# Softmax sums of windowed attention: from accumulated row sums on VectorE and ScalarE to a second set of matmuls and one wide reciprocal

## The chip, the cores and the metric

One NeuronCore of a Trainium2 chip runs the whole program. The metric is the device time of one execution in microseconds (us). The kernel before takes 2319.67 us, the median of three runs (2319.2 to 2320.96). The engines are called as in the profile: PE is TensorE (matmuls), PEld its weight loads, DVE is VectorE, ACT is ScalarE, POOL is GpSimd, SP is SyncE.

## The reference

The model has two layers, each an attention and a feed-forward part with an adaptive layer norm ahead and a gated residual behind. Layer 0 has windowed attention and a mixture of experts, layer 1 has sliding-window attention and a dense feed-forward part with a Walsh-Hadamard transform. The change touches layer 1's attention alone:

```python
q = (x @ Wq + bq); kv = (x @ Wkv + bkv)          # 16 heads of 32, 4 key/value heads; RoPE on q and k
for qs in range(0, S, 128):                        # S = 2048 rows, chunks of 128
    # keys: the 16 first ones ("meta") and those of a window of 128
    scores = jnp.einsum('bhqd,bhkd->bhqk', q_c, k_c) * scale
    scores = jnp.where(allowed, scores, -jnp.inf)
    attn = jax.nn.softmax(scores, axis=-1)
    chunks.append(jnp.einsum('bhqk,bhkd->bhqd', attn, v_c))
return y @ Wo + bo
```

Softmax divides the exponentials by their sum over the keys. The kernel multiplies the unnormalised exponentials with v and divides the product; how it comes by the divisor is what changes.

## The kernel before

The program is a row of phases with a barrier between them: modulation vectors, layer 0's attention and routing, the experts, a short phase, layer 1's attention (this one), the dense feed-forward part. In the attention phase the 2048 rows are 16 tiles of 128 partitions. A turn works on seven tiles at once: `schedule` calls `turn(g, y, p, f, s, a, w)` for m from -4 to 17 on every engine, with g=m+4 (gather of the expert outputs), y=m+3 (their weighted sum into x_res and the statistics of the norm), p=m+2 (normalised h, q and k/v projections, rotation), f=m+1 (transposed q and k), s=m (scores, maxima, exponentials), a=m-1 (transposed probabilities, product with v), w=m-2 (division, output projection, residual). A letter outside 0 to 15 is None and its work is left out. Each engine does its own list in the written order; semaphores make one wait for another.

A turn's order on the engines, with the lines:

- GpSimd: the power -1/2 for the norm (L1457), h times and plus the modulation (L1418, L1461), x_res plus the bias for w (L1465), a gather of the expert rows 0 to 2 of tile g (L1446; ahead of it L1423 and a wait until VectorE has added the rows that the buffers held), rotation of q (L1418, L1438; waits for q, L1767), gather of rows 3 and 4, rotation of k, gather of rows 5 to 7.
- VectorE: h (L1742), output tile times 1/sum (L1748), maxima of the first four heads with the masked scores (L1701, L1705), copies of k (L1758), adds of the rows 0 to 2 (L1723), q plus bias (L1767), the sums for tile a (L1713, L1715, L1717), maxima, adds of the rows 3 and 4, k and v plus bias (L1779, L1781), maxima, residual for w (L1787), adds 5 to 7, maxima, statistics (L1730 to L1734).
- ScalarE: copies between PSUM and SBUF, and the exponentials (L1494), each with `accum_out` giving the row's sum `esum` over the window's keys.
- TensorE: scores (L1555), transposes of h (L1578), of q (L1585), of the probabilities in four parts (L1565; the first part waits for `o_out`, since it overwrites the banks of the output and of the sums), q projection (L1599), k/v projection (L1608), output projection (L1619), transposes of the meta probabilities (L1631) and of the 16 reciprocals a row (L1633), of k (L1640), and at the end the product with v: L1646 spreads the 16 reciprocals with `sel` over the 128 partitions into bank `b_r`, L1649 multiplies the window's keys, L1653 the meta keys.

So before the change a row's sum is made in parts: `esum` by ScalarE, the sum over the 16 meta keys by VectorE, their sum and reciprocal (128x16) by VectorE, a transpose and a spreading matmul on TensorE, and two copies on ScalarE (`rT` L1526, `rb` L1509). The buffers `h`, `st1` and the eight row buffers `yg` are single, so the next turn's use waits for this turn's reader.

## Time and profile before

| | before |
|---|---|
| median of three runs | 2319.67 us |
| the profiled execution | 2319.2 us |
| its span | 2317.4 us |
| PE busy | 2024.0 us (87%) |
| DVE busy | 1094.4 us (47%) |
| ACT busy | 742.8 us (32%) |
| POOL busy | 725.2 us (31%) |
| mean granted clock of TensorE | 0.934 |

The span is the time from the first to the last recorded instruction. A busy time is the sum of an engine's instructions. The granted clock is a share of full speed. The attention phase of layer 1 lies between about 1215 and 1727 us of the span. In a timeline a row gives the start, the duration, the engine, the line, the operation with its operands (out<-in, partitions x elements), how many instructions were merged (x), and in brackets the idle time ahead and what ended it.

### The profile page before, as it was taken

The page shows a single profiled execution, that of the slowest core. Times are in us where ns is not written, and L with a number is a line of the kernel's source. Part 1 is how long each engine was busy: PE and PEld are TensorE (multiplying, and loading weights), DVE is VectorE, ACT ScalarE, POOL GpSimd, SP SyncE. Part 2 cuts the span into 40 slices and gives each one's busy share as a digit, 9 for nine tenths or more (in the row PEclk, how much of TensorE's full clock was granted, in tenths as well). Part 3 has the DMA queues.
Part 4 walks back from the last instruction along what each step waited for, and adds up shares of the span by engine and source line. Part 5 has one row for each costly group of instructions (what it writes and reads, how often), then busy time and mean ns, then how long its engine had stood idle before and what let it go on. Part 6 is the DMA issues. An engine that isn't in the chain of part 4 may idle for free. (4 is left out here: it accounts for less than half of the span.)

```text
span 2317.4 us, 38481 instructions
## 1 busy us (share of the span) xinstructions
PE 2024.0 (87%) x11149; PEld 1332.2 (57%) x11150; DVE 1094.4 (47%) x2952; ACT 742.8 (32%) x1743; POOL 725.2 (31%) x1163
## 2 busy tenths in 40 slices
PE   4799867999999999999972588888867999999998
PEld 2667534555555555555531255555535878878787
DVE  2467667555553222222214677777734444443432
ACT  0233226222222222222210255555642333222322
POOL 0243311222333333333226677777402101011000
PEclk8899879999999999999985679999997999999999
DMA  7556632565555556656625322222011112121210
GB/s 243 181 206 222 229 116 67 184 214 178 190 183 198 193 188 213 214 195 197 215 95 147 88 76 76 81 81 85 6 47 37 64 58 80 64 81 63 73 64 28
DMA packets 122554, 302.32 MB, mean 130 GB/s; under 512 B 24912, under 2 KB 28624, under 8 KB 122320
## 3 DMA queue, kind: packets, MB, share of 16 engines
q1 hardware_dynamic: 73424, 179.04, 22.6%
q0 software_dynamic: 23040, 75.52, 11.4%
q10 hardware_dynamic: 25984, 46.38, 5.4%
q8 instruction: 63, 1.03, 0.2%
q14 instruction: 43, 0.35, 0.0%
HBM read 216.47 MB, written 83.36 MB: 129 GB/s over the span
## 5 line engine op out<-in xcount | busy, mean ns | idle before, releaser
L1166 PE MATMUL bank<-arena 128*128 x1272 | 445.3, 493 | 10.1 <-issue 9.0
L1166 PEld LDWEIGHTS bank<-arena 128*128 128x128 f32 x1272 | 229.6, 190 | 147.1 <-issue 16.5
L1183 PE MATMUL bank<-arena 96*128 x632 | 297.5, 593 | 0.2 <-issue 0.2
L1287 DVE TENSOR_TENSOR arena<-bank,mod 128x512 f32<-128x512 f32 x158 | 109.3, 692 | 215.0 <-PE bank L1183 215.0
L1904 PE MATMUL bank<-x_hi,w_hi 128*128 128x512 f32 x512 | 200.8, 392 | 6.0 <-DVE x_lo L2037 6.0
L1904 PE MATMUL bank<-x_hi,w_lo 128*128 128x512 f32 x512 | 199.4, 389 | 0.0
L1904 PE MATMUL bank<-x_lo,w_hi 128*128 128x512 f32 x512 | 199.2, 389 | 0.0
L1282 DVE TENSOR_TENSOR arena<-arena,bank 128x192 f32<-128x192 f32 x159 | 56.3, 354 | 300.4 <-ACT arena L1204 300.0
L1199 ACT COPY arena<-bank 96x256 f32<-96x256 f32 x158 | 58.2, 368 | 423.9 <-issue 221.8
L1145 POOL DMA_INDIRECT arena<-h_moe,arena x160 | 158.4, 990 | 75.1 <-issue 72.8
L1144 POOL TENSOR_TENSOR arena<-neg_half 128x1 f32<-128x1 f32 x160 | 31.3, 196 | 460.8 <-PE bank L1175 460.7
L2117 DVE SCALAR_TENSOR_TENSOR ffn_arena<-bank,ffn_arena,mod 128x512 f32<-128x512 f32 x64 | 48.1, 751 | 221.4 <-PE bank L1904 174.7
L1183 PEld LDWEIGHTS bank<-arena 96*128 96x128 f32 x632 | 107.3, 190 | 76.3 <-issue 76.3
L1494 ACT ACTIVATE arena<-arena 128x256 f32<-128x256 f32 x256 | 127.0, 499 | 28.1 <-DVE arena L1701 27.8
L1446 POOL DMA_INDIRECT route_hot<-y_moe,pos_u x128 | 123.5, 965 | 32.1 <-issue 27.7
L1723 DVE SCALAR_TENSOR_TENSOR x_res<-route_hot,route_w,x_res 128x512 f32<-128x512 f32 x128 | 115.0, 898 | 25.6 <-DMA route_hot<-y_moe,pos_u 17.0
L1578 PE MATMUL bank<-ident,down_scale 128*128 128x128 f32 x64 | 15.5, 387 | 123.0 <-POOL down_scale L1461 123.0
L1885 POOL TENSOR_TENSOR ffn_arena<-ffn_arena,neg_half 128x1 f32<-128x1 f32 x16 | 8.8, 548 | 359.6 <-DVE ffn_arena L2051 359.6
L1175 PEld LDWEIGHTS bank<-ident,arena 128*128 128x128 f32 x640 | 80.2, 141 | 58.8 <-issue 28.6
L1904 PEld LDWEIGHTS bank<-x_hi,w_hi 128*128 128x128 f32 x512 | 96.1, 188 | 28.7 <-issue 4.8
L1904 PEld LDWEIGHTS bank<-x_hi,w_lo 128*128 128x128 f32 x512 | 96.1, 188 | 20.1
L1904 PEld LDWEIGHTS bank<-x_lo,w_hi 128*128 128x128 f32 x512 | 96.2, 188 | 19.6
(326 smaller groups left out, 3734.7 us busy)
## 6 DMA issues: line engine op xcount, KB each, us to landing
arena<-in_moe_up SPq DMA_DIRECT2D x64, 768.0 KB, 5.0
y_moe<-arena ACTq DMA_DIRECT2D x158, 256.0 KB, 3.0
y_moe<-mod SPq DMA_DIRECT2D x32, 1024.0 KB, 6.7
ffn_arena<-in_ffn_up SPq DMA_DIRECT2D x64, 512.0 KB, 3.2
arena<-in_moe_down SPq DMA_DIRECT2D x64, 384.0 KB, 5.9
arena<-in_L_wmod SPq DMA_DIRECT2D x12, 1024.0 KB, 10.7
x_res<-in_L_attn_x SPq DMA_DIRECT2D x1, 4096.0 KB, 18.0
h_moe<-arena SPq DMA_DIRECT2D x16, 256.0 KB, 6.9
```

The source lines that it names most:

```text
L1145: nc.gpsimd.indirect_dma_start(out=xg[:, b], out_offset=None, in_=h_moe, in_offset=bass.IndirectOffsetOnAxis(ap=st_tok[:, b], axis=0)).the ...
L1166: mm = nc.tensor.matmul(psum[2 + b][:, 0:2 * FI], xgT[:, b, k], up_ring[:, bass.ds((e % RING) * UPW + k * 2 * FI, 2 * FI)], start=(k == 0) ...
L1175: mm = nc.tensor.transpose(psum[b][:, k * P:(k + 1) * P], xg[:, b, k * P:(k + 1) * P], ident[:])
L1183: mm = nc.tensor.matmul(psum[6 + b][:], hiddenT[:, b, n], down_ring[:, bass.ds((e % RING) * DOWNW + n * C, C)], start=(n == 0), stop=(n == 1))
L1199: nc.scalar.copy(hiddenT[:, b], psum[4 + b][0:FH, 0:2 * P].rearrange("p (n q) -> p n q", n=2)).then_inc(hT_out, 1)
L1282: nc.vector.tensor_tensor(hidden[:, b], gate_act[:, b], psum[2 + b][:, FI:2 * FI], ALU.mult).then_inc(hidden_done, 1)
L1287: nc.vector.tensor_tensor(y[:, b], psum[6 + b][:], mod[:, 0, 5], ALU.mult).then_inc(y_out, 1)
L1446: nc.gpsimd.indirect_dma_start(out=yg[:, j], out_offset=None, in_=y_moe, in_offset=bass.IndirectOffsetOnAxis(ap=pos_u[:, t, j:j + 1], axis ...
L1494: nc.scalar.activation(some, some, ACT.Exp, bias=nmx[:, t % 2, n:n + 1], scale=-1.0, accum_out=esum[:, t % 2, n:n + 1]).then_inc(exp_done, 1)
L1723: nc.vector.scalar_tensor_tensor(x_res[:, t], yg[:, j], route_w[:, t, j:j + 1], x_res[:, t], ALU.mult, ALU.add).then_inc(y_sum, 1)
L1904: mm = nc.tensor.matmul(bank, x, y, start=(n == 0), stop=(n == len(passes) - 1))
L2117: nc.vector.scalar_tensor_tensor(inner, up_bank[:], scales[:, 1, f:f + 1], gate_act[:, b], ALU.mult, ALU.mult).then_inc(inner_done, 1)
```

## The change

The sum over the keys is now a matmul. `ones_f` (128x32 of ones) takes the place of v in the local product, and `meta_sum` (ones in the rows of a head's meta keys) that of `v_meta`, so that a second bank, `b_sum`, holds for every output element its divisor, already spread over the 32 partitions of a head group. VectorE takes the reciprocal of the whole 128x512 bank and multiplies. The accumulated sums, the function `sums`, the transpose of the reciprocals, the spreading matmul, `sel`, and the copies into `rT` and `rb` go. Apart from that, VectorE adds the expert rows 5 to 7 ahead of the residual for w and not behind it.

```diff
             v_meta = cv(2, HP, 2, HD)
+            meta_sum = cv(HP, 2, HD)
+            ones_f = cv(HD)
...
-            rb = free[:, C:2 * C]
+            oT, osum = free[:, 0:C].rearrange("p (r n) -> p r n", r=HP), free[:, C:2 * C]
...
                 def exps(t, c):
-                    if t >= 2 and c == 0:
-                        act.wait_ge(r_done, t - 1)
...
-                        nc.scalar.activation(some, some, ACT.Exp, bias=nmx[:, t % 2, n:n + 1], scale=-1.0,
-                                             accum_out=esum[:, t % 2, n:n + 1]).then_inc(exp_done, 1)
+                        nc.scalar.activation(some, some, ACT.Exp, bias=nmx[:, t % 2, n:n + 1], scale=-1.0).then_inc(exp_done, 1)
...
-                        copy(rb, b_r[:]).then_inc(rb_out, 1)
...
-                                copy(rT, bb[0:NHEAD, 2 * P:3 * P]).then_inc(pM_out, 1)
...
-                        pe.wait_ge(r_done, a + 1)
-                        nc.tensor.transpose(bb[0:NHEAD, 2 * P:3 * P], rinv, ident[:]).then_inc(pM_mm, 1)
+                        mm.then_inc(pM_mm, 1)
...
-                        for r in range(HP):
-                            nc.tensor.matmul(b_r[:, r * P:(r + 1) * P], sel[:, r], rT, start=True, stop=True).then_inc(o_mm, 1)
-                        for k in chunks(a):
...
+                        for bank, local, meta in ((b_o, lambda k, c: v[:, keys_of(a, k) % VRING, c], lambda r, c: v_meta[:, c // 2, r, c % 2]),
+                                                  (b_sum, lambda k, c: ones_f, lambda r, c: meta_sum[:, r, c % 2])):
+                            for k in chunks(a):
+                                for c in range(NKV1):
+                                    nc.tensor.matmul(bank[HD * c:HD * c + HD], local(k, c), probT[:, k, c].rearrange("p r n -> p (r n)"),
+                                                     start=(k == 0), stop=False)
+                            for r in range(HP):
+                                for c in range(NKV1):
+                                    mm = nc.tensor.matmul(bank[HD * c:HD * c + HD, r * P:(r + 1) * P], meta(r, c), metaT[:, c // 2],
+                                                          start=False, stop=(r == HP - 1))
+                                    if r == HP - 1:
+                                        mm.then_inc(o_mm, 1)
...
-                    st.did(nc.vector.tensor_copy(sel.rearrange("n r (c d) -> n r c d", c=NKV1),
...
+                    st.did(nc.vector.tensor_copy(meta_sum[:], head))
...
-                def sums(t):
-                    dve.wait_ge(meta_exp, t + 1)
-                    dve.wait_ge(exp_done, NHEAD * t + NHEAD)
...
-                    st.did(nc.vector.tensor_reduce(msum, prob_meta[:, t % 2], AX.X, ALU.add))
-                    st.settle()
-                    st.did(nc.vector.tensor_tensor(msum, msum, esum[:, t % 2], ALU.add))
-                    st.settle()
-                    nc.vector.reciprocal(rinv, msum).then_inc(r_done, 1)
...
                         dve.wait_ge(o_mm, 2 * NKV1 * (w + 1))
                         if w:
                             dve.wait_ge(wo_mm, w)
-                        dve.wait_ge(rb_out, w + 1)
-                        nc.vector.tensor_tensor(oT.rearrange("p r n -> p (r n)"), b_o[:], rb, ALU.mult).then_inc(o_out, 1)
+                        st.did(nc.vector.reciprocal(osum, b_sum[:]))
+                        st.settle()
+                        nc.vector.tensor_tensor(oT.rearrange("p r n -> p (r n)"), b_o[:], osum, ALU.mult).then_inc(o_out, 1)
...
-                    if a is not None:
-                        sums(a)
...
+                    if y is not None:
+                        for j in range(5, TOPK):
+                            add_expert(y, j)
                     if w is not None:
                         dve.wait_ge(wo_mm, w + 1)
                         dve.wait_ge(x_pre, w + 1)
                         nc.vector.tensor_tensor(x_res[:, w], ba[:], x_res[:, w], ALU.add).then_inc(x_out, 1)
-                    if y is not None:
-                        for j in range(5, TOPK):
-                            add_expert(y, j)
```

The rows below are the instruction lists. TensorE at the end of a full turn (the product with v), before; `bank` is PSUM, `arena` SBUF:

```order
L1555 MATMUL bank<-arena 128x272 x4
L1631 MATMUL bank<-ident,mod 128x128 x2
L1633 MATMUL bank<-ident,arena 16x128
L1640 MATMUL bank<-ident,arena 128x128 x4
L1646 MATMUL bank<-arena 128x128 x4
L1649 MATMUL bank<-arena 32x512 x8
L1653 MATMUL bank<-arena 32x128 x16
L1555 MATMUL bank<-arena 128x272 x4
```

The same place after the change, where the lines have moved up:

```order
L1546 MATMUL bank<-arena 128x272 x4
L1622 MATMUL bank<-ident,mod 128x128 x2
L1630 MATMUL bank<-ident,arena 128x128 x4
L1639 MATMUL bank<-arena 32x512 x8
L1643 MATMUL bank<-arena 32x128 x16
L1639 MATMUL bank<-arena 32x512 x8
L1643 MATMUL bank<-arena 32x128 x16
L1546 MATMUL bank<-arena 128x272 x4
```

Two transposed and spread reciprocal steps (L1633, L1646) are gone, and a second pair of 8 and 16 matmuls stands ahead of the next turn's scores. VectorE at the start of a full turn, after the change (L1720 is the h of L1742 before, L1727 the product of L1748 before):

```order
L1720 TENSOR_SCALAR down_scale<-x_res,arena 128x512
L1725 RECIPROCAL mod<-bank 128x512
L1727 TENSOR_TENSOR mod<-bank,mod 128x512
L1690 ISA arena<-bank,mask 128x272
L1690 ISA arena 128x1
```

The 128x512 reciprocal is new between h and the product. It and the product stand ahead of the turn's first maxima.

## Rows read from the trace of the kernel before

**Rows 1.** Busy time in the stretch of turns m=2 to 11, TensorE first

```profile
1348.00:1622.10 274.10, 233.92 (x1610) 145.16 (x1602) 206.54 (x590) 153.79 (x470) 196.06 (x230) 0.90 0.28 80
```

**Rows 2.** VectorE timeline, one turn: start, duration us, engine, line, operation, operands, idle

```profile
1485.45 0.55 DVE L1742 TENSOR_SCALAR down_scale<-x_res,arena 128x512 f32<-128x512 f32 x1 [1.82 <-POOL arena L1457]
1485.91 0.68 DVE L1748 TENSOR_TENSOR mod<-bank,mod 128x512 f32<-128x512 f32 x1
...
1488.69 1.50 DVE L1758 COPY arena<-arena 128x512 f32<-128x512 f32 x1
...
1490.11 2.45 DVE L1723 SCALAR_TENSOR_TENSOR x_res<-route_hot,route_w,x_res 128x512 f32<-128x512 f32 x3
...
1497.23 0.41 DVE L1713 TENSOR_REDUCE arena<-mod 128x16 f32<-128x256 f32 x1
...
1498.54 0.39 DVE L1701 CUSTOM_DVE_ANT_0 arena<-bank,mask 128x272 f32<-128x272 f32 x1
...
1505.93 2.58 DVE L1723 SCALAR_TENSOR_TENSOR x_res<-route_hot,route_w,x_res 128x512 f32<-128x512 f32 x3
```

**Rows 3.** GpSimd timeline, same turn

```profile
1488.64 1.26 POOL L1465 TENSOR_TENSOR x_res<-x_res,arena 128x512 f32<-128x512 f32 x1
...
1492.64 0.19 POOL L1423 TENSOR_TENSOR arena<-neg_half 128x1 f32<-128x1 f32 x1 [2.74 <-DVE x_res L1723]
...
1497.45 1.67 POOL L1418 TENSOR_TENSOR mod<-arena 128x256 f32<-128x256 f32 x2 [0.93 <-issue]
...
1508.59 0.19 POOL L1423 TENSOR_TENSOR arena<-neg_half 128x1 f32<-128x1 f32 x1 [0.63 <-DVE x_res L1723]
```

**Rows 4.** TensorE timeline, the same turn

```profile
1488.74 1.12 PE L1578 MATMUL bank<-ident,down_scale 128*128 128x128 f32 x4 [3.70 <-POOL down_scale L1461]
...
1508.01 1.12 PE L1646 MATMUL bank<-arena 16*128 16x128 f32 x8 [0.26 <-ACT arena L1527]
1509.06 1.92 PE L1649 MATMUL bank<-arena 128*32 128x512 f32 x16
...
1511.79 0.74 PE L1555 MATMUL bank<-arena 32*128 32x272 f32 x8
```

**Rows 5.** VectorE groups by line and shape: busy us, mean ns

```profile
L700 DVE RECIPROCAL arena<-bank 128x8 f32<-128x8 f32 x32 | 4.4, 180 | 2.1 <-PE bank L595 2.1
...
L1717 DVE RECIPROCAL arena<-arena 128x16 f32<-128x16 f32 x16 | 4.1, 254 | 0.6
...
L691 DVE TENSOR_TENSOR route_w<-arena 128x16 f32<-128x16 f32 x8 | 1.3, 168 | 0.0
...
L684 DVE RECIPROCAL arena<-arena 128x2 f32<-128x2 f32 x8 | 1.3, 167 | 0.3
```

**Rows 6.** GpSimd timeline, turn m=0

```profile
1301.80 0.19 POOL L1423 TENSOR_TENSOR arena<-neg_half 128x1 f32<-128x1 f32 x1 [2.87 <-DVE x_res L1723]
...
1306.28 1.66 POOL L1418 TENSOR_TENSOR mod<-arena 128x256 f32<-128x256 f32 x2 [0.60 <-issue]
...
1319.94 0.58 POOL L1457 TENSOR_TENSOR arena<-arena,neg_half 128x1 f32<-128x1 f32 x1
```

**Rows 7.** VectorE timeline, first turn with outputs and the last turns

```profile
1348.03 0.55 DVE L1742 TENSOR_SCALAR down_scale<-x_res,arena 128x512 f32<-128x512 f32 x1 [2.54 <-POOL arena L1457]
...
1622.14 0.55 DVE L1742 TENSOR_SCALAR down_scale<-x_res,arena 128x512 f32<-128x512 f32 x1 [1.81 <-POOL arena L1457]
...
1633.23 0.69 DVE L1767 TENSOR_TENSOR arena<-bank,arena 128x512 f32<-128x512 f32 x1 [3.98 <-PE bank L1599]
...
1657.09 0.69 DVE L1767 TENSOR_TENSOR arena<-bank,arena 128x512 f32<-128x512 f32 x1 [3.98 <-PE bank L1599]
...
1672.46 0.69 DVE L1748 TENSOR_TENSOR mod<-bank,mod 128x512 f32<-128x512 f32 x1 [3.25 <-PE bank L1653]
...
1674.85 0.42 DVE L1758 COPY arena<-arena 128x512 f32<-128x512 f32 x1
...
1721.56 0.69 DVE L1748 TENSOR_TENSOR mod<-bank,mod 128x512 f32<-128x512 f32 x1 [5.36 <-PE bank L1653]
```

More of the change, by code:

```diff
@@ L1343, in adaln_two_layers @@
             st1, r1 = cv(8), cv(2)
-            nmx, esum = cv(2, NHEAD), cv(2, NHEAD)
-            msum, rinv = cv(NHEAD), cv(NHEAD)
-            rT, sel = cv(P)[0:NHEAD], cv(HP, P)[0:NHEAD]
+            nmx = cv(2, NHEAD)
             spare = cv(2)
             free = mod[:, 0].rearrange("p j c -> p (j c)")
-            oT = free[:, 0:C].rearrange("p (r n) -> p r n", r=HP)
-            rb = free[:, C:2 * C]
+            oT, osum = free[:, 0:C].rearrange("p (r n) -> p r n", r=HP), free[:, C:2 * C]
             hT = free[:, 2 * C:3 * C].rearrange("p (k n) -> p k n", k=KC)
@@ L1358, in adaln_two_layers @@
                      "kv_rows", "roped_q", "roped", "qT_mm", "q_in", "kx_done", "kT_mm", "k_in", "s_mm", "mx_done", "meta_sub",
-                     "exp_done", "meta_exp", "r_done", "rb_out", "pT_mm", "pT_out", "pM_mm", "pM_out", "o_mm", "o_out", "wo_mm", "x_pre", "x_out",
+                     "exp_done", "meta_exp", "pT_mm", "pT_out", "pM_mm", "pM_out", "o_mm", "o_out", "wo_mm", "x_pre", "x_out",
                      "spread_done", "meta_mm", "v_meta_done", "dve_steps", "pool_steps")
@@ L1362, in adaln_two_layers @@
              kv_rows, roped_q, roped, qT_mm, q_in, kx_done, kT_mm, k_in, s_mm, mx_done, meta_sub,
-             exp_done, meta_exp, r_done, rb_out, pT_mm, pT_out, pM_mm, pM_out, o_mm, o_out, wo_mm, x_pre, x_out,
+             exp_done, meta_exp, pT_mm, pT_out, pM_mm, pM_out, o_mm, o_out, wo_mm, x_pre, x_out,
              spread_done, meta_mm, v_meta_done, dve_steps, pool_steps) = (psem("b_" + n) for n in names)
@@ L1450, in _ @@
                 st.did(nc.gpsimd.memset(kT[:], 0.0))
+                st.did(nc.gpsimd.memset(ones_f, 1.0))
                 st.settle()
@@ L1504, in turn @@
                 def turn(g, y, p, f, s, a, w):
-                    if w is not None:
-                        act.wait_ge(o_mm, 2 * NKV1 * w + HP)
-                        if w:
-                            act.wait_ge(o_out, w)
-                        copy(rb, b_r[:]).then_inc(rb_out, 1)
                     if p is not None:
@@ L1589, in turn @@
                         pe.wait_ge(kv_rows, 1)
-                        nc.tensor.matmul(b_r[:, 0:NKV1 * HD], spread, v[0:META, 0].rearrange("p h d -> p (h d)"), start=True, stop=True).then_inc(meta_mm, 1)
+                        nc.tensor.matmul(b_sum[:, 0:NKV1 * HD], spread, v[0:META, 0].rearrange("p h d -> p (h d)"), start=True, stop=True).then_inc(meta_mm, 1)
                     if a is not None:
@@ L1643, in turn @@
                         pe.wait_ge(pT_out, copies_before(a + 1, 0))
-                        pe.wait_ge(pM_out, 2 * a + 2)
-                        for r in range(HP):
-                            nc.tensor.matmul(b_r[:, r * P:(r + 1) * P], sel[:, r], rT, start=True, stop=True).then_inc(o_mm, 1)
-                        for k in chunks(a):
-                            for c in range(NKV1):
-                                nc.tensor.matmul(b_o[HD * c:HD * c + HD], v[:, keys_of(a, k) % VRING, c], probT[:, k, c].rearrange("p r n -> p (r n)"),
-                                                 start=(k == 0), stop=False)
-                        for r in range(HP):
-                            for c in range(NKV1):
-                                mm = nc.tensor.matmul(b_o[HD * c:HD * c + HD, r * P:(r + 1) * P], v_meta[:, c // 2, r, c % 2], metaT[:, c // 2],
-                                                      start=False, stop=(r == HP - 1))
-                                if r == HP - 1:
-                                    mm.then_inc(o_mm, 1)
+                        pe.wait_ge(pM_out, a + 1)
+                        for bank, local, meta in ((b_o, lambda k, c: v[:, keys_of(a, k) % VRING, c], lambda r, c: v_meta[:, c // 2, r, c % 2]),
[10 more added lines that the diff above has]
+                                        mm.then_inc(o_mm, 1)
                 schedule(turn)
@@ L1682, in meta_values @@
                     head = meta_head.rearrange("p (c r) -> p r c", c=2).unsqueeze(3).to_broadcast([P, HP, 2, HD])
+                    st.did(nc.vector.tensor_copy(meta_sum[:], head))
                     dve.wait_ge(meta_mm, 1)
                     for n in range(2):
-                        rows = b_r[:, n * 2 * HD:(n + 1) * 2 * HD].rearrange("p (c d) -> p c d", c=2)
+                        rows = b_sum[:, n * 2 * HD:(n + 1) * 2 * HD].rearrange("p (c d) -> p c d", c=2)
                         st.did(nc.vector.tensor_tensor(v_meta[:, n], rows.unsqueeze(1).to_broadcast([P, HP, 2, HD]), head, ALU.mult))
```

11 lines of the change are left out of this document (4 added, 7 removed).

## The prediction

> **What bounds the kernel now.** I read the page first: the profiled execution took 2319.2 us, 2317.4 of it span, and the median of the runs is 2319.67, so a sum made against the profile needs 0.5 us to stand against the median. Then the busy time in three stretches of the phase that the change touches, layer 1's attention, about 512 us [rows 1]. In its 274.1 us middle TensorE is busy 85%, VectorE 75%, GpSimd 72%: no engine is full, so a ring of waits sets the pace, and the question is which engines it passes. I number the turns as the code does: m is the tile whose scores are computed. The 274.1 us from 1348.03 to 1622.14 are the ten turns m=2 to 11 [rows 2, 7], 27.41 us each.
>
> The timelines of one turn give the ring [rows 2, 3]. GpSimd normalises (L1457), VectorE makes h (L1742, 1485.45), then scales the output (L1748), takes maxima, copies kx (L1758) and adds three expert rows (L1723, done at 1492.56). GpSimd had been idle and starts at 1492.64: it gathers the next three rows, rotates q from 1497.45, gathers, rotates k, and at 1508.59 starts the last gather, again on VectorE's adds (done 1508.51). That gather and L1457 release the next L1742. TensorE sits outside: it ends the turn's scores at about 1485.0 and waits 3.70 us for h [rows 4]. So before the change the ring is VectorE 7.1 us (1485.45 to 1492.56) plus GpSimd 20.3 us (27.41 less 7.11), and of the latter 0.9 us before the rotation and 0.6 us before each of two gathers are waits on VectorE.
>
> Two facts about sharing are needed. L1758 lasts 1.50 us in the turn, ending 0.3 us after GpSimd's L1465 does, but 0.42 us in the turn at 1674.85 when GpSimd is idle [rows 2, 3, 7]. From the start of L1748 to the end of L1758 the turn needs 4.28 us with GpSimd busy and 2.81 without. L1748, which reads a bank, keeps its length, 0.68 and 0.69 us. The Trainium skill says the same ("SBUF — State Buffer", section "Who interferes with whom"): an instruction of VectorE with at most one SBUF input, outside the 2-port modes, does not contend with GpSimd. By that rule the new reciprocal, which reads a bank, is neither slowed by GpSimd nor slows it, and can cover GpSimd's time.
>
> **The change, part by part.**
> (1) The reciprocal of 128x512 from a bank, once for each w, 16 in all, between the end of the output matmuls and L1748. The trace has no such shape. Its own reciprocals cost 167 ns for 128x2 and 254 ns for 128x16 [rows 5], so 87 ns for 14 elements, 6.2 ns an element; another operation (L691) takes 168 ns over 16 elements. That gives 0.154 + 512 x 0.0062 = 3.3 us. From below the bound is any 128x512 from a bank, 0.69 us [rows 2]; from above I let the slope be a third steeper (the two widths are narrow), 4.3 us. I take 3.35 us, since the slope comes from the same operation; 0.04 us goes to the wait for its own result.
> The Trainium skill ("VectorE: DVE Perf Modes", "First, the fixed hardware budget") describes the reciprocal as an iterative divide with a repeat count of 8. If that meant 8 cycles an element at the page's 0.96 GHz, an estimate would be 4.3 us; the slope above is nearer six.
>
> (2) The sums chain (L1713, L1715, L1717) goes from after L1767: 1.31 us from 1497.23 to the first maxima instruction [rows 2], 16 times. x_res+=ba (L1787), a 128x512 from a bank as L1748 is, moves behind three adds, which brings the adds 0.6 us forward and puts L1787 2.5 us back. Both make VectorE release GpSimd's later gathers sooner.
>
> (3) TensorE loses L1633 and L1646 and gets a second set of L1649/L1653. From the start of L1649 to the end of the stride of L1653 is 1508.01+1.05=1509.06 to 1511.79, 2.73 us [rows 4]: added. Removed: L1646's 1.05, its 0.26 wait and some 0.1 for L1633, together 1.4 us. Net +1.3 us a turn; the end of the output matmuls (o_mm) comes at 16.5 us after the start of L1767 instead of 15.2 (1657.09 to 1672.3, where L1748 stops waiting) [rows 7].
>
> (4) ScalarE loses two copies a turn and 16 accumulator reads. It waits for others in every stretch, so I count nothing. The x_out wait ahead of L1640 is late by nothing either: L1787 ends at 10.2 us after L1767, where TensorE comes to L1640 at 10.4.
>
> (5) At the start: the copy into sel (1.4 us) goes, meta_sum and a small memset come; the meta matmul there waits for h more than for VectorE. Together with the turn m=1, which loses the sums but has no reciprocal yet, I take -1 us (bounds 0 and -2.5).
>
> **The steady turns.** New VectorE leg, from the start of L1742: 0.46 to the reciprocal, 3.35+0.04, L1748 to L1758 2.73 (uncovered length less the overlap of 0.08: GpSimd's three operations end at 4.46, within the reciprocal, so the 1.47 us of blocking is gone), three adds 2.45: 9.03 us, against 7.11. So the ring gets 1.9 us longer, not 3.4. Is the reciprocal held by o_mm? That comes 16.5 us after L1767; L1767 itself is at 9.1 (TensorE at full clock: L1565 after o_out at 4.6, 0.9, and 3.6 for L1599) to 11.2, so o_mm at 25.6 to 27.7 against 27.7 for the reciprocal's turn: just not.
> GpSimd's leg without waits on VectorE: the turn m=0, where nothing but 0.6 us before the rotation is waited for, shows it: adds done at 1301.72, L1457 ending 1320.54, 18.8 us [rows 6], less the 0.6 gives 18.24 to the start of L1742. After the change q is ready before the gathers end (L1767+0.7 is at most 11.9; the rotation can start at 9.03+4.0=13.0) and the adds 3 to 7 are done before they are asked for. Sum 9.03+18.24=27.27 us, against 27.41: -0.14 a turn, -1.4 us in ten. The bounds from contention in GpSimd's leg are 17.5 and 19 us, so the ten turns hold -9 to +6 us.
>
> **The last turns.** From m=12 GpSimd has nothing to gather, then nothing at all, and the chain passes VectorE and TensorE alone: in m=14, 15 and 16 L1748 waits for o_mm (3.25 us idle before it in m=14, 5.36 in m=17) [rows 7]. There the reciprocal stands bare.
> - m=12: from L1742 (1622.14) to L1767 (1633.23) 11.1 before; 9.1 to 11.2 after: -0.5. From L1767 to the next L1767 23.86 before (1633.23 to 1657.09). After: o_mm at 16.5, reciprocal and L1748 to 20.7, L1565 0.9, L1599 3.6: 25.3, +1.4.
> - m=13: TensorE has no gap there; its tail adds +1.3.
> - m=14 and 15: each reciprocal and wait +3.4, minus the sums, 0.83 us when GpSimd is idle, plus tail 1.3: +3.9 each, +7.8.
> - m=16: +3.4+1.3=+4.7; the sums were not on the path.
> - m=17: +3.4 before the last L1748.
> Sum: -0.5+1.4+1.3+7.8+4.7+3.4=+18.1 us.
> Total: -1-1.4+18.1=+15.7; 2319.2+15.7=2334.9, and against the median 2335.4. I say 2335.
>
> **Rivals.**
> A. Faster: the reciprocal runs like any other operation from a bank, 0.69 us. For it: a 128x8 from a bank takes only 180 ns [rows 5], which lies between both readings. Against it: the 254 ns. Then o_mm and h limit the turn: o_mm 16.5, L1748 end at 18.0, h at 18.5, L1578 to L1599 5.3 to 6 (the clock as after 1651), about 25 us, -2.4 x 10; the last turns 18.1-5x2.7=+4.6; start -1: 2299. The point from which it decides is about 2.0 us for the reciprocal: below it five bare ones and the ring cost less than the sums give.
> B. GpSimd's leg loses more of its contention than m=0 shows (17.2 instead of 18.24): -1.2 a turn for ten turns, 2323; with half of it 2329.
> C. A second ring, TensorE's: with 1.6 us more busy time in a turn the clock is granted worse early in the turn (its mean is 0.90 now), L1767 comes at 12 and o_mm at 28.5, 0.8 us late in each turn: 2343. For it: the wait computed above is closed to within 0.1 us.
> D. The slope of the reciprocal is 8 ns an element, 4.3 us: ring and five bare ones carry 0.9 us each, 15 x 0.9: 2349.
>
> **How the numbers follow.** Forecast with its neighbours (2328 to 2341) 55%; A 9%; B 14%, which falls mostly within 2320 to 2328; C 14%; D 8%. The range must leave out at most 2 in 10: it drops A and the far ends of D, 2321 to 2347. This kernel's runs tell 0.2%, 4.6 us, from no change. Faster: A and a trace of B, 10%. Same (2315 to 2324.3): half of B and the edge between A and the forecast, 11%. Slower 79%.
>
> **What would show it.** The reciprocal's duration in the profile after: 3.3 us confirms step 1, 0.7 is rival A, 4.3 rival D. L1758's successor at 0.41 us in steady turns confirms the blocking is covered. Turns of 27.3 us with no idle time of GpSimd ahead of rotation and later gathers confirm the ring; an idle wait of the reciprocal on the output matmuls there is rival C. From the last h to the last x_res, 104.6 us before, 122.7 after confirms the last turns. I would be wrong most if one reciprocal of 512 elements does not continue the slope of 2 to 16, since everything hangs on it.

## The result and the profile after

The kernel after takes 2357.02 us, the median of four runs (2355.34 to 2362.7), against 2320.32 us for the kernel before on the same chip: a ratio of 1.0162, 95% interval 1.0143 to 1.018. The change costs 36.7 us. The forecast was 15.7 us more, 2335 us with a range to 2347: the direction came true, the size did not, and the time lies outside the range.

The profiled execution of after took 2370.22 us (span 2366.9), 13 us above the median of its runs, and a second profile of the same kernel (e10 below) is read beside it. I count the phase as the prediction did, from the first h to the last x_res.

| | before | after | difference | forecast |
|---|---|---|---|---|
| first h to the h of turn m=2 | 110.2 | 108.9 | -1.3 | -1 |
| ten turns, m=2 to 11 | 274.1 | 292.7 | +18.6 | -1.4 |
| last turns, h of m=12 to the end of the last residual | 104.6 | 132.2 | +27.6 | +18.1 |

They make +44.9 us; the rest of the 51.0 us between the two profiled executions lies outside this stretch. The first h alone came 3.4 us later, and over all runs of this study it came between 1227 and 1244 us, so the stretch, not the whole time, is compared between profiles.

The busy times of the whole program, from the page of after:

```profile
PE 2059.5 (87%) x11764; PEld 1340.5 (57%) x11766; DVE 1122.9 (47%) x2920; ACT 708.0 (30%) x1455; POOL 726.6 (31%) x1164
```

And those of its ten turns and its last turns, with the columns of [rows 1] (stretch, length, the engines' busy times with TensorE first, granted clock, DMA share, GB/s):

```profile
1350.20:1642.90 292.70, 249.15 (x1990) 144.50 (x1989) 225.46 (x571) 131.34 (x290) 196.24 (x230) 0.94 0.27 75
1642.90:1775.10 132.20, 108.08 (x904) 65.15 (x904) 68.18 (x186) 55.17 (x121) 25.89 (x27) 0.88 0.01 3
```

Against [rows 1] TensorE is 15.2 us busier in the ten turns and VectorE 18.9 us, while GpSimd's 196 us has not moved. The last turns are granted a mean clock of 0.88; the same stretch of before, 104.6 us, had 0.97.

The reciprocal, from the groups of VectorE by line (min/median/max ns):

```profile
L1725 DVE RECIPROCAL mod<-bank x16: 3356/3357/3358, 1351.3 to 1764.9; 128x512 f32<-128x512 f32 x16
its engine sat idle before it (us, times) until:
  PE bank L1643: 42.3, 16
```

3.357 us each, where 3.35 had been worked out from widths of 2 and 16 [rows 5]. But it waited for the product with v in every one of its 16 uses, 42.3 us in all and 19.4 us in the ten turns. The forecast had it "just not" held in the full turns.

Now the place where one turn passes into the next, on two engines. The turn that begins with the h at 1523.27 takes 30.02 us, the one before it 27.65. VectorE of after, from the q of the shorter turn on:

```profile
1506.22 0.69 DVE L1746 TENSOR_TENSOR arena<-bank,arena 128x512 f32<-128x512 f32 x1 [1.23 <-PE bank L1590]
...
1508.55 2.17 DVE L1694 TENSOR_TENSOR mod<-arena 128x64 f32<-128x64 f32 x1
1510.64 2.42 DVE L1701 SCALAR_TENSOR_TENSOR x_res<-route_hot,route_w,x_res 128x512 f32<-128x512 f32 x2
...
1515.20 2.80 DVE L1701 SCALAR_TENSOR_TENSOR x_res<-route_hot,route_w,x_res 128x512 f32<-128x512 f32 x3
1517.92 0.68 DVE L1767 TENSOR_TENSOR x_res<-bank,x_res 128x512 f32<-128x512 f32 x1
...
1523.27 0.55 DVE L1720 TENSOR_SCALAR down_scale<-x_res,arena 128x512 f32<-128x512 f32 x1 [1.94 <-POOL arena L1457]
1526.53 3.36 DVE L1725 RECIPROCAL mod<-bank 128x512 f32<-128x512 f32 x1 [2.72 <-PE bank L1643]
1529.92 0.69 DVE L1727 TENSOR_TENSOR mod<-bank,mod 128x512 f32<-128x512 f32 x1
...
1532.23 0.42 DVE L1737 COPY arena<-arena 128x512 f32<-128x512 f32 x1
```

GpSimd of after, where it starts to rotate q:

```profile
1508.97 1.66 POOL L1417 TENSOR_TENSOR mod<-arena 128x256 f32<-128x256 f32 x2
```

TensorE of after at the same place:

```profile
1516.22 0.44 PE L1622 MATMUL bank<-ident,mod 128*128 128x128 f32 x2
1518.75 0.63 PE L1630 MATMUL bank<-ident,arena 128*128 128x128 f32 x4 [2.10 <-DVE x_res L1767]
1519.31 3.20 PE L1639 MATMUL bank<-arena 128*32 128x512 f32 x16
1522.26 1.53 PE L1643 MATMUL bank<-arena 128*32 128x128 f32 x32
1523.61 1.90 PE L1639 MATMUL bank<-arena 128*32 128x512 f32 x16
1525.33 1.06 PE L1643 MATMUL bank<-arena 128*32 128x128 f32 x32
...
1530.71 1.94 PE L1556 MATMUL bank<-ident,arena 128*128 128x128 f32 x8 [2.64 <-issue]
```

What the reader is to see. q is made at 1506.22; TensorE is done with L1622 at 1516.66, 10.4 us later, just as forecast. The residual (L1767), on which the transposes of k wait, ends at 1518.60, 12.4 us after q instead of 10.2. TensorE stands 2.10 us, and the product with v that follows begins at the low clock, 1.2 GHz (3.20 us for 16 matmuls that take 1.90 at 1523.61, where the granted clock is 1.00). So the output matmuls are done 20.3 us after q, not 16.5; the reciprocal waits 2.72 us for them; and TensorE then waits 2.64 us for the scaled output ("issue" here: L1727 ends at 1530.61, L1556 starts at 1530.71). The two engines wait for each other in turn, and the q of this turn comes 13.3 us after its h. In before TensorE's wait, 3.70 us, stood ahead of the transposes of h [rows 4].

The residual is late in every one of the ten turns, 11.0 to 12.5 us after q, but the low clock is not in every one. From the first L1639 to the next turn's scores TensorE needs 7.0 us here, at a mean granted clock of 0.76, and so in one other turn. In the remaining eight it needs 6.9 to 7.2 us at a granted clock of 1.00, because its matmuls, mostly those for the sums, start late. The turn before the one above:

```profile
1491.85 1.90 PE L1639 MATMUL bank<-arena 128*32 128x512 f32 x16
1493.56 0.61 PE L1643 MATMUL bank<-arena 128*32 128x128 f32 x13
1494.33 0.41 PE L1643 MATMUL bank<-arena 128*32 128x128 f32 x4 [0.16 <-issue]
1495.05 0.30 PE L1643 MATMUL bank<-arena 128*32 128x128 f32 x2 [0.31 <-issue]
1495.78 0.65 PE L1643 MATMUL bank<-arena 128*32 128x128 f32 x13 [0.43 <-issue]
1496.37 0.74 PE L1546 MATMUL bank<-arena 32*128 32x272 f32 x8
```

The same stretch takes 5.3 us in all ten turns of e1. What holds TensorE in these pauses the profile doesn't show, and the second profile of after has none of them: their cause stays open. They lengthen this stretch by some 13 us in the ten turns of this one profile.

All ten turns together, the waits of TensorE in them (us in total, times, longest):

```profile
PE bank L1556 <- issue: 18.3, 8, 2.6
PE bank L1630 <- DVE x_res L1767: 13.8, 10, 2.2
PE bank L1569 <- POOL down_scale L1461: 5.2, 3, 1.8
PE bank L1639 <- issue: 3.5, 5, 1.0
PE bank L1643 <- issue: 3.1, 8, 1.0
```

Before, TensorE waited 36.2 us for h (ten times) and not at all for the residual.

### The profile page after: what moved, and what is told of

Its sections match the earlier page's. It is cut to its first block and busy times, and to the rows that moved or that the text cites. A ratio compares the mean times of both kernels' runs of the same rounds, so it can differ in the third digit from the quotient of the medians.

```text
span 2366.9 us, 39347 instructions
## 1 busy us (share of the span) xinstructions
PE 2059.5 (87%) x11764; PEld 1340.5 (57%) x11766; DVE 1122.9 (47%) x2920; ACT 708.0 (30%) x1455; POOL 726.6 (31%) x1164
## 5 line engine op out<-in xcount | busy, mean ns | idle before, releaser
L1144 POOL TENSOR_TENSOR arena<-neg_half 128x1 f32<-128x1 f32 x160 | 31.4, 196 | 462.8 <-PE bank L1175 462.6
L1492 ACT ACTIVATE arena<-arena 128x256 f32<-128x256 f32 x256 | 109.2, 502 | 18.7 <-DVE arena L1690 18.6
L1556 PE MATMUL bank<-ident,arena 128*128 128x128 f32 x496 | 78.4, 309 | 34.3 <-issue 31.9
L1881 PEld LDWEIGHTS bank<-x_lo,w_hi 128*128 128x128 f32 x512 | 96.2, 188 | 19.4
```

The lines of the kernel that those rows point to most:

```text
L1492: nc.scalar.activation(some, some, ACT.Exp, bias=nmx[:, t % 2, n:n + 1], scale=-1.0).then_inc(exp_done, 1)
L1556: mm = nc.tensor.transpose(psum[4 + k][:, r * P:(r + 1) * P], slot(t, c)[:, r, at:at + P], ident[:])
L1881: mm = nc.tensor.matmul(bank, x, y, start=(n == 0), stop=(n == len(passes) - 1))
```

## The experiments

Each was compared with the kernel before on the same chip (medians of 2317.84 to 2321.74 us; compare by the ratio, since the chips differ). "Ten turns" and "last turns" are the stretches of the table above, each from that kernel's own profile.

| run | timed, us | ratio to before, 95% | ten turns | last turns |
|---|---|---|---|---|
| before | 2319.67 | | 274.1 | 104.6 |
| after | 2357.02 | 1.0162 (1.0143-1.018) | 292.7 | 132.2 |
| e10, after again | 2359.16 | 1.017 (1.015-1.0191) | 283.2 | 135.7 |
| e1, after with the residual ahead of the adds | 2355.79 | 1.0146 (1.0111-1.0181) | 279.7 | 131.7 |
| e11, e1 with TensorE's wait filled in the last turns | 2346.65 | 1.0116 (1.0094-1.0139) | 279.6 | 124.6 |
| e3, after with a cheap operation for the reciprocal | 2315.64 | 0.9974 (0.9963-0.9985) | 262.0 | 108.6 |
| e5, e3 with the residual ahead of the adds | 2323.01 | 1.0005 (0.9993-1.0017) | 265.9 | 110.6 |
| e7, after with more work for TensorE behind h | 2364.15 | 1.0176 (1.0152-1.02) | 284.5 | 130.4 |
| e8, after with the sum matmuls twice | 2387.36 | 1.0292 (1.026-1.0324) | 298.6 | 145.7 |
| e2, before with the adds ahead of the residual | 2305.15 | 0.9935 (0.9913-0.9956) | 260.5 | 102.2 |
| e6, before with an unused reciprocal | 2351.61 | 1.014 (1.0123-1.0156) | 281.9 | 125.0 |
| e12, e2 and e6 together | 2358.66 | 1.0164 (1.0142-1.0187) | 291.8 | 128.7 |
| e9, e2 with the sums later | 2307.16 | 0.9944 (0.9926-0.9962) | 261.7 | 107.1 |
| e13, e2 with the adds 0 to 2 earlier | 2306.69 | 0.9944 (0.9923-0.9965) | 258.3 | 104.0 |

**The order of the residual, in after.** The adds of the rows 5 to 7 go back behind the residual.

```diff
-                    if y is not None:
-                        for j in range(5, TOPK):
-                            add_expert(y, j)
                     if w is not None:
                         ...
                         nc.vector.tensor_tensor(x_res[:, w], ba[:], x_res[:, w], ALU.add).then_inc(x_out, 1)
+                    if y is not None:
+                        for j in range(5, TOPK):
+                            add_expert(y, j)
```

> The changed kernel with one edit undone: VectorE adds the residual (x_res += ba) ahead of the expert rows 5 to 7 again. Theory O (the order): in the profile after, TensorE waits 13.8 us in ten turns for the residual ahead of the transposes of k, and after such a wait the product with v runs at the lower clock, so a ring through TensorE sets turns of 30 us. Undone, the ring through GpSimd (27.3 us a turn, as predicted) is left: 292.7 us for ten turns become 273 to 278, the whole 2338 to 2342. Theory R (the reciprocal alone): the 3.36 us on VectorE and the clock that falls while TensorE waits for it are the whole loss, the order is innocent: 2352 to 2358.

Measured: the turns are all alike, 27.8 to 28.1 us, the waits for the residual are gone, and TensorE waits for h again (34.8 us in ten turns). VectorE of this kernel in one turn:

```profile
1543.29 0.55 DVE L1720 TENSOR_SCALAR down_scale<-x_res,arena 128x512 f32<-128x512 f32 x1 [2.56 <-POOL arena L1457]
1543.76 3.35 DVE L1725 RECIPROCAL mod<-bank 128x512 f32<-128x512 f32 x1
...
1549.78 2.45 DVE L1701 SCALAR_TENSOR_TENSOR x_res<-route_hot,route_w,x_res 128x512 f32<-128x512 f32 x3
...
1571.06 0.55 DVE L1720 TENSOR_SCALAR down_scale<-x_res,arena 128x512 f32<-128x512 f32 x1 [2.55 <-POOL arena L1457]
```

And GpSimd in the same turn:

```profile
1552.31 0.19 POOL L1422 TENSOR_TENSOR arena<-neg_half 128x1 f32<-128x1 f32 x1 [4.56 <-DVE x_res L1701]
...
1556.23 1.67 POOL L1417 TENSOR_TENSOR mod<-arena 128x256 f32<-128x256 f32 x2
```

This is the ring that the prediction described: VectorE's leg 1543.29 to 1552.23, 8.94 us (forecast 9.03), the reciprocal with no wait, GpSimd without a wait ahead of the rotation, its leg 18.83 us (forecast 18.24; 18.8 to 19.2 in the ten turns). The turn is 27.77 us instead of 27.27, and ten of them cost 5.6 us where -1.4 was forecast. The timed gain over after is not resolved: the two intervals overlap, and the 2338 to 2342 us of theory O did not come. So the order explains the pattern of waits and the scatter, and at most a few us of the median. GpSimd's leg says why: in the order of after it is 18.3 us in all ten turns, so what one order loses in waits the other loses for the most part in this leg.

**After again.** No edit.

> The changed kernel, nothing edited: its profiled execution was 13 us above its median, and its ten full turns were six of 29.9 us and four of 27.7. Theory M (the mix of turns varies from one execution to another): another profile shows another mix and a time nearer 2357. Theory F (the mix is fixed): the same ten turns, 292.7 us.

Measured: turns of 27.2, 28.4 and 30.1 us in another mix (283.2 us in ten), against 27.7 to 30.1 in the first profile (292.7). The mix can be read off this trace, which is free of the pauses: a turn takes 27.2 us behind a turn whose residual ended 11.0 us after q (four times), 28.4 behind one where it ended at 12.0 to 12.1 and the product with v kept the high clock (twice), and 30.0 to 30.1 behind one where it ended at 12.1 to 12.4 and the granted clock of that product was 0.76 (three times). The reciprocal has no wait in the five turns of 27.2 us, which is the forecast's 27.27, and waits 10.2 us in the other five. In the first profile it waits in all ten, 19.4 us: that is nearly all of the 9.5 us between the two. The last turns, 132.2 and 135.7, are as bad in both.

**The same order alone, in before.** The diff of the first experiment read backwards, on the kernel before.

> The kernel before with only the order of the change: expert rows 5 to 7 are added ahead of the residual. Theory O: the residual comes 2.5 us later and TensorE, which reached the transposes of k 1.1 us after the residual was done, waits about 1.4 us there; but it has 3.7 us of idle time ahead of h in each turn, so the wait is absorbed unless the product with v then runs at the lower clock; VectorE frees GpSimd 0.6 us sooner: 2314 to 2322, and the order costs only in company with the reciprocal. Theory R: no more than noise, 2317 to 2322. A rival: the order costs by itself, over 2326.

Measured: some 15 us faster than before (interval 10 to 20), under the range of every theory on record, with turns of 25.4 to 26.9. I had not seen this gain in the edit. TensorE of this kernel in one turn:

```profile
1524.65 1.09 PE L1640 MATMUL bank<-ident,arena 128*128 128x128 f32 x4 [1.75 <-DVE x_res L1790]
1525.67 2.07 PE L1646 MATMUL bank<-arena 16*128 16x128 f32 x8
1527.67 3.64 PE L1649 MATMUL bank<-arena 128*32 128x512 f32 x16
...
1532.90 0.66 PE L1578 MATMUL bank<-ident,down_scale 128*128 128x128 f32 x4
...
1533.83 1.04 PE L1565 MATMUL bank<-ident,arena 128*128 128x128 f32 x8
```

TensorE now waits ahead of L1640 (20.1 us in the ten turns) and less ahead of h (10.3 us in six waits; before, 36.2 us in ten). The low clock that follows the wait falls on the product with v, 3.64 us against 1.92 in [rows 4], and not on h to q: L1578 takes 0.66 us instead of 1.12, L1565 1.04 instead of 1.92. From h to q pass 8.7 to 9.2 us where it had been 10.4 to 11.6, and before that stretch was on the ring, since GpSimd waited for q (0.93 us in [rows 3]). It no longer does, nor for the adds ahead of its later gathers (0.63 us each before). The wait has moved to where TensorE had slack. That the clock, and not VectorE's earlier adds, makes the gain is read from the trace here; e9 below bears on it.

**The reciprocal without its cost.** `nc.vector.reciprocal(osum, b_sum[:])` becomes `nc.vector.tensor_scalar(osum, b_sum[:], 1.0, None, ALU.mult)`. Once with the order of after, once with the residual first. What these two leave out is the division: they multiply by the sums.

> The changed kernel with the 128x512 reciprocal replaced by a multiplication by 1 of the same bank, 0.69 us instead of 3.36; the output is not divided by the sums but multiplied. Theory R: everything over the kernel before comes from the reciprocal: 2300 to 2315. Theory O: the wait for the residual stays; turns of 27 to 28 us, and the last turns give back 5 x 2.7 us: 2318 to 2330.

> The changed kernel with both edits: the residual first, and the multiplication by 1 in place of the reciprocal (the output is multiplied by the sums). What is left of the change: the matmuls for the sums against the spread, the sums and copies gone. Theory R: same as the run with the cheap operation alone, within 4 us. Theory O: 8 to 15 us less than that one. As rival A of the prediction had it for this price: about 2299.

Measured: the reciprocal is worth 41 us in the order of after, 33 us in the other. All the rest of the change together (matmuls for sums, the copies that go) is no difference: 1.0005 with the old order. Between these two the order of after is the faster one, by 7 us with intervals apart, where theory O had it slower by 8 to 15 and theory R equal: with a cheap operation the order gains, as in e2. And at the price of rival A, 0.69 us, the change takes 2315.64 us, not the 2299 that A had: its ten turns save 12.1 us, not 24, while its last turns are as A said (+4.0 for +4.6). The last turns fall to 108.6 and 110.6 us at clocks of 1.00 and 0.98. TensorE of the first of the two there:

```profile
1698.47 1.06 PE L1556 MATMUL bank<-ident,arena 128*128 128x128 f32 x8 [1.63 <-issue]
...
1703.19 3.60 PE L1610 MATMUL bank<-arena,mod 128*128 128x512 f32 x8
```

The same turn as below, with a wait shorter by the reciprocal's 2.67 us (3.36 less 0.69), and no low clock behind it.

**The reciprocal without the change.** Before, with a reciprocal of `b_r` ahead of the scaling whose result nobody uses:

```diff
                         dve.wait_ge(rb_out, w + 1)
+                        st.did(nc.vector.reciprocal(unused, b_r[:]))
+                        st.settle()
                         nc.vector.tensor_tensor(oT.rearrange("p r n -> p (r n)"), b_o[:], rb, ALU.mult).then_inc(o_out, 1)
```

> The kernel before plus one edit: a reciprocal of 128x512 of the bank of spread reciprocals into an unused buffer, at the place where the change has its own, its result not used. Theory S (the sum as predicted, clock aside): the ring through GpSimd gets 1.9 us longer less nothing (the sums stay): 10 x 1.9, and 5 bare ones of 3.4: +36, 2356. Theory K (the clock): TensorE waits for the reciprocal ahead of the transposes of the probabilities and comes back at its lower clock, 1 to 1.5 us more in each of the last six turns: +40 to +48, 2360 to 2370, and the last turns take 24 us more than before, not 17.

Measured: +31.6 us timed, about the 33 us by which e1 and e5 differ; ten turns +7.8, last turns +20.4. Both theories had more, 2356 (with +19 in the ten turns) and 2360 to 2370; in the last turns the measured 20.4 lies between S's 17 and K's 24, at a granted clock of 0.89 against 0.97 before. (Its profiled execution, 2336.7 us, was 15 us under the median; its first h came 10.7 us earlier than that of before, ahead of all that is compared.)

**Both edits on before.** The reciprocal above and the order of the second kernel.

> The kernel before with the change's order and with the unused reciprocal, but with the sums as before and no second set of matmuls. Where the order alone gains 15 us. Theory O2 (the order gains where TensorE has slack ahead of the reciprocal's end, and the reciprocal alone takes that slack away): the gain is lost, 2348 to 2356. Theory T (it is lost because the second set of matmuls makes TensorE's tail 1.3 us longer): the gain is kept here, 2332 to 2340.

Measured: 2358.66 us, at least no faster than the reciprocal alone, though the order alone had gained 15 us. TensorE waits 21.0 us for the residual and 18.9 for the scaled output in ten turns, most of which are 28.3 or 29.9 us long, and VectorE 18.4 us for the product with v, though there is no second set of matmuls here. The order gains only as long as TensorE's slack is there to be spent; the reciprocal spends it. On record this was O2 (the gain is lost, 2348 to 2356) against T (it is kept, 2332 to 2340): T fell, and the time is 3 us above the range of O2.

**TensorE kept busy in full turns.** In after the transposes of q are issued six times (`for c in 6 * tuple(range(NKV1))`), so that TensorE works while the reciprocal runs.

> The changed kernel, with the four transposes of q written six times over (the same values), so that TensorE works through 2.4 us of the wait for the reciprocal. Theory K: the granted clock in turns that hold these transposes stays at its higher level, the stretch from the transposes of the probabilities to the end of the q projection falls from 5.8 to 4.5 us, and the kernel gains 1 us or more in each of some 12 turns: 2335 to 2348. Theory S (the clock is a symptom and the turns are set by GpSimd and the waits): no gain, 2353 to 2362.

Measured: the clock stays up behind the wait (L1556 1.07 us for 8 instead of 1.94, L1590 3.60 instead of 4.11), and nothing is gained: 2364.15 us. The first turns lose 6 us to the added work (115.1 against 109.3), and in the ten turns TensorE still waits 9.8 us for the residual and the reciprocal 10.6 us for the product with v. Theory K (2335 to 2348) fell for the whole, though its mechanism is in the trace.

**TensorE's wait filled in the last turns alone.** On e1, when there is no tile p, 32 transposes of the identity go into the free bank ahead of the first part of the probabilities:

```diff
+                        if p is None:
+                            pe.wait_ge(pM_out, a)
+                            for k in range(32):
+                                nc.tensor.transpose(bb[:, (k % 4) * P:(k % 4 + 1) * P], ident[:], ident[:])
                         turn_probs(a, 0)
```

> The changed kernel with the residual first (2355.8 as timed before), and in the last turns, where there is no tile to project, 32 transposes of the identity into a free bank fill TensorE's wait for the reciprocal. Theory K (the clock): TensorE comes back at its higher level, the transposes of the probabilities take 1.04 instead of 1.94 us and the last output projections 3.6 instead of 5.1 and 5.4: the last turns go from 131.7 to 121 to 125 us, the whole to 2345 to 2349. Theory S (the last turns are long for another reason): the same time, or 1 to 2 us more in each for the transposes that run over the end of the wait.

Measured: within the 2345 to 2349 us of theory K, 9 us less than e1 by the medians and 7 by the ratios, whose intervals overlap; against after itself, 1.0162, they are apart. The profile shows where it comes from: ten turns unchanged, last turns 131.7 to 124.6 us. TensorE of after in the turn m=16 and at the end:

```profile
1745.16 1.94 PE L1556 MATMUL bank<-ident,arena 128*128 128x128 f32 x8 [4.30 <-issue]
1747.87 1.94 PE L1556 MATMUL bank<-ident,arena 128*128 128x128 f32 x8 [0.77 <-ACT arena L1499]
1750.58 1.94 PE L1556 MATMUL bank<-ident,arena 128*128 128x128 f32 x8 [0.77 <-ACT arena L1499]
1752.31 5.11 PE L1610 MATMUL bank<-arena,mod 128*128 128x512 f32 x8
...
1769.03 5.36 PE L1610 MATMUL bank<-arena,mod 128*128 128x512 f32 x8 [4.26 <-DVE mod L1727]
```

And with the wait filled:

```profile
1723.69 3.71 PE L1588 MATMUL bank<-ident 128*128 128x128 f32 x32
1728.06 1.06 PE L1556 MATMUL bank<-ident,arena 128*128 128x128 f32 x8 [0.66 <-issue]
1729.99 1.06 PE L1556 MATMUL bank<-ident,arena 128*128 128x128 f32 x8 [0.87 <-ACT arena L1499]
1731.88 1.06 PE L1556 MATMUL bank<-ident,arena 128*128 128x128 f32 x8 [0.82 <-ACT arena L1499]
1732.78 3.60 PE L1614 MATMUL bank<-arena,mod 128*128 128x512 f32 x8
...
1747.99 5.40 PE L1614 MATMUL bank<-arena,mod 128*128 128x512 f32 x8 [4.25 <-DVE mod L1731]
```

The data wait is the same length; only what TensorE did in it differs. Filled, the transposes and the projection take their 1.06 and 3.60 us. The granted clock over the first transposes is 0.50 in after and 1.00 here. The last projection was left without a filling and stayed at 5.40.

**The sum matmuls twice.** A third set, into `b_sum` again, ahead of the second.

> The changed kernel with the matmuls for the sums issued twice (the same result), 2.7 us more of TensorE's time at the end of each turn. If TensorE's tail is on the path of every turn, as the waits of the reciprocal on the product with v suggest (42.3 us in 16), +2.7 x 15 = +40, 2397. If GpSimd's ring sets the ten full turns and TensorE only the last ones: +14 to +20, 2371 to 2377.

Measured: +30.3 us on after, against 16 x 2.6 = 42 if all of it were bare; neither number on record (2397, and 2371 to 2377) came. Six of the ten turns are 30.9 to 31.0 us, with a wait of the reciprocal of 3.6 us in each, and the last turns get 13.5 us longer. So TensorE's length bears on the long turns, yet the ten turns lose only 5.9 us on the first profile of after, whose pauses are missing here, and 15.4 on the second.

**Two tries on the faster kernel.** The sums behind the residual (e9), and the adds 0 to 2 ahead of the first maxima (e13), each on top of the order alone.

> No part of the matmul sums: the kernel before with the change's order (expert rows 5 to 7 ahead of the residual), and with the sums for tile a moved behind the residual, out of the stretch between q and the adds. A test of where the order alone (2305) has its gain. If VectorE's release of GpSimd is the ring, 1.3 us less ahead of the adds gives 0.5 to 1.3 us a turn: 2292 to 2300. If the gain of the order was the clock alone (the wait moved from ahead of h to ahead of the transposes of k), no more comes: 2302 to 2308, or worse, since TensorE then waits for the late sums.

> A version to beat both: the kernel before with the change's order (2305), and with the expert rows 0 to 2 added right after the scaled output, ahead of the first maxima. In the run with the order alone GpSimd has one wait left in a turn, 2.87 us for these adds, and the ring is VectorE 7.1 plus GpSimd 18.4. The adds 1.5 to 2 us earlier (they then share SBUF with GpSimd's work on h): turns of 24 to 25 us for 25.4, 2290 to 2300. Rival: h comes later for the sharing, and TensorE with 22.9 us of work in a turn becomes the ring: 2303 to 2312.

Measured: neither is better than the order alone. e9 takes 2307.16 us, where the explanation of the order's gain by the clock had asked for 2302 to 2308 and that by VectorE's earlier release of GpSimd for 2292 to 2300; TensorE waits for the late sums in place of the residual (ahead of L1633, 22.2 us in eleven waits). In e13 some turns fall to 24.8 us, but others are 26.5 to 28.3, and its rival's range (2303 to 2312) held.

## Why the prediction was wrong, step by step

- **Step 1, the reciprocal: right.** 3.357 us for 3.35; with it rivals A (0.69 us, 2299) and D (4.3 us, 2349) fall. That D's time is nearer to the result than the forecast is chance. By the Trainium skill ("VectorE: DVE Perf Modes", "First, the fixed hardware budget") the estimate had been 4.3 us if its repeat count meant 8 cycles an element; the trace doesn't agree, and the measured 3.357 us is 6.3 cycles an element, an estimate by the 0.96 GHz of the same page.
- **Covered blocking: right for L1758, missed elsewhere.** The copy (L1737 now) takes 0.42 us in full turns against 1.50 in [rows 2]. The reciprocal keeps 3.35 to 3.36 us with GpSimd busy or idle. So the trace agrees with the rule of the Trainium skill on instructions with at most one SBUF input ("SBUF — State Buffer", "Who interferes with whom").
- **Step 2: its own effect was missed.** The small subtraction behind the maxima that follow q (L1705, now L1694) took 0.49 us before; at 1508.55 of after it takes 2.17 us. It ends 0.09 us after the pair of GpSimd's L1417 does, and so in each of the seven turns in which it takes 1.2 us or more; in the other three it takes 0.23. What moved is GpSimd's rotation, which before waited for q and began 0.83 us after q's start, and now begins 1.8 to 4.1 us after it. The removed sums shift the subtraction by only 1.1 us and are not needed for it: in e2, which keeps them, it takes 1.2 to 2.1 us in nine of ten turns. It has two inputs from SBUF, and by the Trainium skill ("SBUF — State Buffer", "Who interferes with whom") such an instruction contends with GpSimd's reads. The trace agrees, 0.23 us without and 2.17 with.
- **Step 3, the work of TensorE: the term was right, what it led to was not.** The second set is there (3.20+1.53 and 1.90+1.06 us at 1519 to 1526), but "o_mm at 16.5 us" (the end of the output matmuls) became 20.3. In e1, where TensorE has no wait for the residual, the next scores begin 16.3 us after q in every turn: the term itself holds.
- **Step 4, "late by nothing": failed.** The residual ends 12.4 us after q in the turn shown, 11.0 to 12.5 in the ten turns. Here the 2.2 us too much are for the most part the blocked subtraction above (2.17 less 0.23 to 0.49, 1.7 to 1.9 us) and slower adds (2.80 for 2.58). Behind it come the wait of 2.10 us and 1.3+0.5 us of low clock (3.20 less 1.90, 1.53 less 1.06), 3.9 us together: the 3.8 by which the output matmuls are late. In the turns at 11.0 the subtraction is not held, but the three adds behind it take 3.34 us, and TensorE waits 0.7 us.
- **"Just not": failed with it, and this is the ten turns.** The two legs of the ring were right: in the ten turns of after GpSimd's is 18.3 us for 18.24, in the five turns of e10 without a wait VectorE's is 8.95 for 9.03, and these turns take 27.2 us for 27.27. The reciprocal's wait for the product with v, put at nothing, is what was missed: 19.4 us in the first profile, whose ten turns lie 20.0 above the forecast (18.6 for -1.4), and 10.2 us in the second, which lies 10.5 above it. In e1, without step 4's error, the wait is gone in all ten turns, and there GpSimd's leg is 0.6 to 0.9 us longer: +5.6 us. Of the first profile's excess the pauses of unknown cause have a part. With the waits rival C's ring is real; but its reason was a slower clock, and what fed it was the residual.
- **Rival B** (a shorter leg of GpSimd) fell: 18.3 us in after where 17.2 was wanted.
- **Step 5**, the start: -1.3 for -1, right.
- **The last turns: mis-sized, 27.6 (27.1 in e1, 31.1 in e10) for 18.1.** The mechanism, bare reciprocals, was right and its terms can be read off. From one residual to the next in m=14 and 15 came +5.1 and +5.6 for 3.9 each, in m=16 +8.6 for 4.7, in m=17 +6.4 for 4.7 (the forecast's 3.4 for the last reciprocal and the 1.3 of a tail, one of which stands in each of these stretches), and from the q of m=12 to the next +2.8 for 1.4. What was left out is TensorE's clock behind the longer waits. For m=16: the start of the transposes to that of the projection 7.15 us against 4.72 before, and the projection 5.11 against 3.60, 3.9 us in all: 4.7+3.9=8.6. For m=17: 5.36 against 3.70, 1.7 us: 4.7+1.7=6.4. Filling the waits of m=14 to 16 gave 7.1 us back in the profile (e11), which shows it; the 1.7 us of the last projection, left unfilled, are read from its row alone.

The sums: for e1, where the turns don't scatter, -1.3+5.6+27.1=31.4 us in the profile, 34.1 timed; for after as e10 ran it, -0.9+9.1+31.1=39.3 us in the profile, 41.3 timed on its chip. What the forecast of 15.7 lacks is the reciprocal's wait in the full turns and the clock in the last ones. What part of the waits the mean run of after has, 36.7 and 41.3 us timed, stays open, since two executions show 19.4 and 10.2 us.

The range was too narrow because I bounded each duration but priced no change of TensorE's clock, though [rows 4] had L1578 at 1.12 us behind a wait, the same that takes 0.66 in e2, and because I took a wait closed to within 0.1 us as no wait. Of the cases on the slower side rival C alone, with 14%, had the clock in it.

## What to carry to other kernels

When a change lengthens a wait of TensorE, add to the bare wait the work that stands right behind it at the low clock, from rows of the same trace at both levels: here 9.5 us on 18 in the last turns. When two engines shift against each other, ask what small instruction now comes to stand against the neighbour's port, and who waits behind it. A ring and a side path closed to within 0.1 us, as here, should be taken as held in part of the turns. And split a change on the chip: the best kernel of this study is one reordering that came with it, 2305.15 us (0.9935), and it was hidden by the reciprocal.

## What the runs showed of the hardware

- A reciprocal of 128x512 from a bank takes 3.35 to 3.36 us on VectorE, in all 16 uses, against 0.69 us for a multiplication of that shape: 6.3 ns for each element over the 128x16 one of [rows 5], where 128x2 and 128x16 differ by 6.2.
- After a wait of 4.30 us TensorE's next 128x128 transposes ran at the 1.2 GHz level (granted clock 0.50), 1.94 us for eight; in the same place with a wait of 1.63 us, or with 3.71 us of other transposes in the wait, they took 1.06 us, at the 2.4 GHz level (1.00). Which work bears the low level depends on where the wait stands: L1578 took 1.12 us behind the wait in before and 0.66 in e2, where L1649 took 3.64 for 1.92, and the kernel gained 15 us with nothing removed.
- A 128x64 subtraction of VectorE with two SBUF inputs took 2.17 us in place of 0.23 beside GpSimd's operations and ended 0.09 us after them, and the residual behind it came later.
- Two executions of one program differed by 9.5 us in ten turns at a mean clock of 0.94 and 0.93. One had pauses of TensorE within a row of matmuls, at a granted clock of 1.00 and with no engine waited for, which made that row 6.9 to 7.2 us long in place of 5.3; the other had none.
